# Layer norm whose inverse root moves from two ScalarE tables to a power on GpSimd

## The chip, the core and the metric

The kernel runs on one core of one Trainium2 chip. The metric is the device time of one execution in microseconds (us). A profiled execution also leaves a trace, in which every instruction has its engine, its line of the program, its start and its duration. The engines are TensorE (PE for matmuls, PEld for the loads of their weights), VectorE (DVE), ScalarE (ACT), GpSimd (POOL) and the queue engine SyncE (SP).

## The reference

A tower of small models is applied to 64 sequences of 45 tokens with 128 features, 2880 tokens in all: an LSTM, a Sinkhorn mixture of experts, a selective scan, a transformer block with experts, a long convolution, SwiGLU experts, a self-attention and another layer of experts. In front of every part stands a layer norm over the 128 features. The reference of it is short:

```python
def _layernorm(x, axis=-1, eps=1e-05):
    m = jnp.mean(x, axis=axis, keepdims=True)
    v = jnp.var(x, axis=axis, keepdims=True)
    return (x - m) / jnp.sqrt(v + eps)
```

All numbers are float32.

## The kernel before

Activations lie with the feature on the 128 partitions and the token in the free dimension, as `k.h`, `k.n` and `k.r` of shape 128 x 2880. Work over tokens goes in `NLC` = 6 chunks of `LC` = 480 columns. Since the mean runs over partitions, it is a matmul: `k.mean_w` is a 128 x 128 matrix that holds 1/128 everywhere, so one product gives the mean of every column on all partitions.

The program is a row of stages. Each is a `Core` with its own tiles and semaphores, and `block()` puts a barrier of all engines (line 77) ahead of it; a second one ends it (line 53). So nothing of a stage overlaps the next. Weights of the next stage are fetched by SP during its norm (`ahead`, line 195).

`layernorm` (line 173) is called 11 times, as ln1, ln2, ln3, ln3b, ln4, ln4a, ln4b, ln5, ln6, ln7 and ln8; the trace calls the ones with a number alone `ln`. It has four passes over the 6 chunks, with semaphores between the engines:

- Line 202, TensorE: the mean of each chunk into the PSUM tile `stat`. Line 211, VectorE: the centred values `xc` = source - mean, to SBUF.
- Line 229, ScalarE: the square of `xc` into `sq`. Line 205, TensorE: the mean of the squares, over `stat` again.
- Line 233, ScalarE: the logarithm of the variance plus eps. Line 237, ScalarE: the exponential of -1/2 times that. Two little calls (lines 226 and 235) bring in the function tables ahead of time.
- Line 216, VectorE: the product of `xc` and the inverse root. ln3b, ln4a and ln4b also scale and shift it (line 219), and ln3b adds it to `h` (line 222).

The two passes of line 233 and line 237 are loops that run one after the other, since a table load lies between them:

```python
                act.activation(sq[:, ts(i, LC)], stat[:, i, 0:LC], ACT.Ln, bias=k.eps[:, 0:1])
            act.drain()
            act.activation(root_table[:, 1:2], k.eps[:, 0:1], ACT.Exp)
            with act.Fori(0, NLC) as i:
                act.activation(sq[:, ts(i, LC)], sq[:, ts(i, LC)], ACT.Exp, scale=-0.5).then_inc(rooted, 1)
```

GpSimd has no part in the norm. It is otherwise used for indirect transfers, and for simple element-wise work: line 463 adds a 128 x 64 tile in the LSTM, line 592 multiplies a 128 x 360 tile by a mask in attention, and lines 595 and 1127 copy.

Of the kernel before, what the change touches and what calls it, by code (L numbers as in the profile page):

```python
# [10 lines left out]
ALU = mybir.AluOpType  # L11
ACT = mybir.ActivationFunctionType
AX_X = mybir.AxisListType.X

P = 128
# [4 lines left out]
NTOK = B * T  # L20
# [3 lines left out]
LC = 480  # L24
NLC = NTOK // LC
# [3 lines left out]
BANK = 512  # L29
# [3 lines left out]
def ts(i, n):  # L33
    return bass.ts(i, n)
# [46 lines left out]
def constants(nc, k):  # L81

    with Core(nc, "const") as c:
        zeroed = c.sem("zeroed")
        block = c.block()

        @block.gpsimd
        def _(pool):
            pool.memset(k.ident[:], 0.0).then_inc(zeroed, 1)
            pool.wait_ge(zeroed, 2)  # L90
            pool.affine_select(out=k.ident[:], in_=k.ident[:], compare_op=ALU.not_equal, fill=1.0, base=0,
                               pattern=[[-1, P]], channel_multiplier=1)

        @block.vector
        def _(dve):
            dve.memset(k.mean_w[:], 1.0 / P)
            dve.memset(k.ones[:], 1.0)
            dve.memset(k.eps[:], EPS)
            dve.memset(k.zeros[:], 0.0)


def patch_projection(nc, k, x, w, b):
# [70 lines left out]
def layernorm(nc, k, name, src, dst, gamma=None, beta=None, onto=None, ahead=()):  # L173

    with Core(nc, name) as c:
        xc = c.sb("xc", [P, NTOK])
        sq = c.sb("sq", [P, NTOK])
        stat = c.ps("stat", [P, NLC, BANK])  # L180
        root_table = c.sb("root_table", [P, 2])
        mean_done, centred, squared = c.sem("mean_done"), c.sem("centred"), c.sem("squared")
        var_done, rooted = c.sem("var_done"), c.sem("rooted")
        affine_in, ahead_in = c.sem("affine_in"), c.sem("ahead_in")
        if gamma is not None:
            gb = c.sb("gb", [P, 2])
        block = c.block()

        @block.sync
        def _(sp):  # L190
            if gamma is not None:
                sp.dma_start(gb[:, 0:1], gamma.rearrange("(d o) -> d o", o=1)).then_inc(affine_in, 16)
                sp.dma_start(gb[:, 1:2], beta.rearrange("(d o) -> d o", o=1)).then_inc(affine_in, 16)
            for weights, source in ahead:
                sp.dma_start(weights, source, allow_slow_non_contiguous=True).then_inc(ahead_in, 16)
            if ahead:
                sp.wait_ge(ahead_in, 16 * len(ahead) + 1)

        @block.tensor
        def _(pe):  # L200
            with pe.Fori(0, NLC) as i:
                pe.matmul(stat[:, i, 0:LC], k.mean_w[:], src[:, ts(i, LC)], start=True, stop=True).then_inc(mean_done, 1)
            with pe.Fori(0, NLC) as i:
                pe.wait_ge(squared, i + 2)
                pe.matmul(stat[:, i, 0:LC], k.mean_w[:], sq[:, ts(i, LC)], start=True, stop=True).then_inc(var_done, 1)

        @block.vector
        def _(dve):
            with dve.Fori(0, NLC) as i:
                dve.wait_ge(mean_done, i + 2)  # L210
                dve.tensor_tensor(xc[:, ts(i, LC)], src[:, ts(i, LC)], stat[:, i, 0:LC], ALU.subtract).then_inc(centred, 1)
            if gamma is not None:
                dve.wait_ge(affine_in, 33)
            with dve.Fori(0, NLC) as i:
                dve.wait_ge(rooted, i + 2)
                dve.tensor_tensor(dst[:, ts(i, LC)], xc[:, ts(i, LC)], sq[:, ts(i, LC)], ALU.mult)
                if gamma is not None:
                    dve.drain()
                    dve.tensor_scalar(dst[:, ts(i, LC)], dst[:, ts(i, LC)], gb[:, 0:1], gb[:, 1:2], ALU.mult, ALU.add)
                if onto is not None:  # L220
                    dve.drain()
                    dve.tensor_tensor(onto[:, ts(i, LC)], onto[:, ts(i, LC)], dst[:, ts(i, LC)], ALU.add)

        @block.scalar
        def _(act):
            act.activation(root_table[:, 0:1], k.eps[:, 0:1], ACT.Ln)  # L226
            with act.Fori(0, NLC) as i:
                act.wait_ge(centred, i + 2)
                act.activation(sq[:, ts(i, LC)], xc[:, ts(i, LC)], ACT.Square).then_inc(squared, 1)

            with act.Fori(0, NLC) as i:
                act.wait_ge(var_done, i + 2)
                act.activation(sq[:, ts(i, LC)], stat[:, i, 0:LC], ACT.Ln, bias=k.eps[:, 0:1])
            act.drain()
            act.activation(root_table[:, 1:2], k.eps[:, 0:1], ACT.Exp)
            with act.Fori(0, NLC) as i:
                act.activation(sq[:, ts(i, LC)], sq[:, ts(i, LC)], ACT.Exp, scale=-0.5).then_inc(rooted, 1)


def lstm(nc, k, W0, U0, b0, W1, U1, b1, slots):  # L240
# [229 lines left out]
def shared(nc, ctx):  # L470
    k = Shared()
    def sb(name, shape, dt=F32):
        return ctx.enter_context(nc.sbuf_tensor(name, shape, dt))
    k.h = sb("h", [P, NTOK])
    k.n = sb("n", [P, NTOK])
    k.r = sb("r", [P, NTOK])
    k.ident = sb("ident", [P, P])
    k.mean_w = sb("mean_w", [P, P])
    k.ones = sb("ones", [P, P])
    k.eps = sb("eps", [P, 1])  # L480
    k.zeros = sb("zeros", [P, P])
    k.lags = sb("lags", [P, T])
    return k
# [1240 lines left out]
def transformer_moe(nc, k, ln1_g, ln1_b, wq, wk, wv, wo, ln2_g, ln2_b, wr, w1, b1, w2, b2, slots_in, slots_out, cap, beside):  # L1724

    with Core(nc, "a1") as c:
        q, kk, v = c.sb("q", [P, NTOK]), c.sb("k", [P, NTOK]), c.sb("v", [P, NTOK])
        out = project(nc, k, "out1", [(k.n, wo, True)], k.r, onto_too=k.h)
        out_weights = next(out)
        behind(lambda w: layernorm(nc, k, "ln4a", k.n, k.r, ln1_g, ln1_b, ahead=w + out_weights),  # L1730
               project(nc, k, "qkv1", [(q, wq, False), (kk, wk, False), (v, wv, False)], k.r))
        attention(nc, k, "att1", q, kk, v, k.r, False)
        for _ in out:
            pass
    behind(lambda w: layernorm(nc, k, "ln4b", k.n, k.r, ln2_g, ln2_b, ahead=w),
           capacity_moe(nc, k, wr, w1, b1, w2, b2, slots_in, slots_out, 2, cap, beside))
# [857 lines left out]
def audio_tower(nc, a, tan, dft, out):  # L2594
# [9 lines left out]
    with ExitStack() as ctx:  # L2604
        k = shared(nc, ctx)
        constants(nc, k)
        patch_projection(nc, k, a["x"], a["L0_tok_W"], a["L0_tok_b"])
        norm = lambda name: lambda weights: layernorm(nc, k, name, k.h, k.n, ahead=weights)
        behind(norm("ln1"), lstm(nc, k, *[a["L0_attn_" + n] for n in ("W0", "U0", "b0", "W1", "U1", "b1")], slots_in))
        behind(norm("ln2"), sinkhorn_experts(nc, k, a["L0_ffn_gate_weight"], a["L0_ffn_experts"], gate_rows))  # L2610
        free_semaphores(nc, taken)
        behind(norm("ln3"), selective_scan(
            nc, k, *[a["L1_attn_" + n] for n in ("W_inT", "W_xT", "W_dt_aug", "b_dt", "A_log", "D_param", "W_outT")]))
        layernorm(nc, k, "ln3b", k.r, k.n, a["L1_attn_gamma"], a["L1_attn_beta"], onto=k.h)
        layernorm(nc, k, "ln4", k.h, k.n)
# [13 lines left out]
        behind(norm("ln8"), relu_moe(nc, k, a["L3_ffn_Wr"], a["L3_ffn_br"], a["L3_ffn_W"], a["L3_ffn_b2"], slots_in, slots_out3, out))
# [46 lines left out]
```

## Time and profile before

| | before |
|---|---|
| median of 3 runs | 2682.61 us (2672.71 to 2684.97) |
| the profiled execution, its own time | 2676.36 us |
| its span, first to last instruction | 2674.9 us |
| mean granted clock of TensorE, as a share of 2.4 GHz | 0.734 |
| busy: PE, DVE, ACT, POOL | 64%, 38%, 26%, 28% |

The span leaves out 1.5 us that lie around it. Busy shares are means over stages that have quite different limits.

### The profile page before, as it was taken

Reading aid. Unit: us, or ns where it says so; the run is one execution under the profiler, and the core shown is the slowest. Engines: PE = TensorE matmul, PEld = TensorE weight load, DVE = VectorE, ACT = ScalarE, POOL = GpSimd, SP = SyncE. Lnnn points to the kernel's source line nnn. Section 1 sums busy time; section 2 is a strip of 40 time slices with the busy share of each in tenths; the row PEclk is TensorE's granted clock in tenths of the full one; section 3 lists DMA queues with packets and bytes.
Section 4 is the critical chain, followed back from the end, with each engine's and each line's share of the span. In section 5 each row is a group of like instructions: output and inputs, shape, how many; then the busy total and the mean of one; then the engine's idle time right before and its main releaser. Section 6 shows DMA issues by size and latency. Waiting matters only on the chain. (4 is left out here: it accounts for less than half of the span.)

```text
span 2674.9 us, 39115 instructions
## 1 busy us (share of the span) xinstructions
PE 1720.8 (64%) x10679; PEld 1195.5 (45%) x10679; DVE 1012.7 (38%) x2657; ACT 682.5 (26%) x1604; POOL 737.4 (28%) x982
## 2 busy tenths in 40 slices
PE   6999635469955399925827702886000898995794
PEld 2444312236624399922506302885000345663783
DVE  2555466445434222266774401332222104553100
ACT  4455303423320044302200100332000542222041
POOL 1000000014303322271003774223775003320324
PEclk9999767688755599956955756998555996565587
DMA  2600032000020177610000114997111000000073
GB/s 100 196 1 1 9 134 74 5 0 0 0 47 20 52 215 227 195 41 11 1 0 25 44 46 138 337 347 233 44 44 43 16 0 1 0 0 0 22 261 100
DMA packets 211664, 202.58 MB, mean 76 GB/s; under 512 B 24745, under 2 KB 183852, under 8 KB 211231
## 3 DMA queue, kind: packets, MB, share of 16 engines
q1 hardware_dynamic: 152825, 123.72, 15.7%
q0 software_dynamic: 26368, 60.47, 7.0%
q10 hardware_dynamic: 32384, 17.37, 2.1%
q8 instruction: 38, 0.62, 0.1%
q14 instruction: 49, 0.40, 0.0%
HBM read 152.25 MB, written 50.10 MB: 76 GB/s over the span
## 5 line engine op out<-in xcount | busy, mean ns | idle before, releaser
L2177 POOL DMA_INDIRECT slots_in<-moe_xtok,moe_slot x168 | 176.0, 1047 | 220.8 <-DVEq L2253 168.9
L2504 POOL DMA_INDIRECT gather_got<-slots_out,moe_slot x168 | 182.1, 1084 | 84.8 <-issue 50.6
L2457 DVE COPY experts_xT<-experts_x_ps 128x512 f32<-128x512 f32 (+1 forms) x68 | 42.7, 629 | 344.8 <-PE experts_x_ps L2346 344.8
L2363 PE MATMUL experts_up_ps<-experts_xT,experts_w 128*128 128x128 f32 x1088 | 142.2, 286 | 33.1 <-DMA experts_w<-in_L_ffn_W 25.5
L592 POOL TENSOR_TENSOR att_km<-a_k,att_head_mask 128x360 f32<-128x360 f32 x128 | 98.8, 793 | 201.4 <-PE att_vT_ps L700 200.6
L2363 PEld LDWEIGHTS experts_up_ps<-experts_xT,experts_w 128*128 128x128 f32 x1088 | 131.5, 198 | 41.6 <-issue 18.0
L2517 PE MATMUL gather_back<-ident,gather_mix 120*128 120x120 f32 x24 | 6.4, 421 | 208.1 <-DVEq L2550 208.1
L226 ACT ACT_TABLE_LOAD x11 | 14.1, 1283 | 474.1 <-PEq L77 474.1
L2346 PE MATMUL experts_x_ps<-ident,experts_rows 128*128 128x128 f32 x240 | 39.1, 282 | 138.7 <-DMA experts_rows<-slots_in 138.7
L2301 POOL DMA_DIRECT2D experts_w<-in_L_ffn_W x120 | 65.0, 541 | 213.6 <-issue 213.6
L1585 PE MATMUL expert_y_ps<-expert_w,expert_hid 128*90 128x128 f32 x1024 | 123.5, 274 | 0.0
L712 PE MATMUL att_o_ps<-att_vT,att_pT 45*45 45x16 f32 x2048 | 119.2, 212 | 3.1 <-ACT att_pT L618 2.0
L712 PEld LDWEIGHTS att_o_ps<-att_vT,att_pT 45*45 45x45 f32 x2048 | 113.1, 157 | 15.4 <-issue 13.9
L1617 ACT ACTIVATE expert_hid<-expert_hid_ps,moe_b1T 128x180 f32<-128x180 f32 x256 | 84.3, 412 | 121.6 <-PE expert_hid_ps L1573 121.6
L1585 PEld LDWEIGHTS expert_y_ps<-expert_w,expert_hid 128*90 128x90 f32 x1024 | 114.3, 159 | 0.1
L2517 PEld LDWEIGHTS gather_back<-ident,gather_mix 120*128 120x128 f32 x24 | 4.1, 217 | 210.1 <-DVEq L2550 210.1
L698 PE MATMUL att_pT_ps<-ident,att_prob 109*45 109x109 f32 x512 | 84.3, 328 | 20.3 <-ACT att_prob L608 19.7
L1573 PE MATMUL expert_hid_ps<-expert_xT,expert_w 128*128 128x180 f32 x512 | 91.4, 323 | 2.2 <-DMA expert_w<-in_L_ffn_w 1.7
L2377 PE MATMUL experts_y_ps<-experts_w,experts_hid 128*128 128x128 f32 x672 | 92.1, 280 | 0.5 <-DVE experts_hid L2465 0.5
L2346 PEld LDWEIGHTS experts_x_ps<-ident,experts_rows 128*128 128x128 f32 x240 | 29.5, 146 | 139.8 <-DMA experts_rows<-slots_in 139.8
L1665 POOL DMA_DIRECT2D slots_out<-expert_y x64 | 43.8, 684 | 174.8 <-DVE expert_y L1640 174.8
L682 PE MATMUL att_sc<-att_km,att_qs 128*45 128x360 f32 x256 | 82.2, 737 | 11.9 <-POOLq L596 11.9
(465 smaller groups left out, 3795.1 us busy)
## 6 DMA issues: line engine op xcount, KB each, us to landing
expert_w<-in_L_ffn_w SPq DMA_DIRECT2D x128, 256.0 KB, 3.4
experts_w<-in_L_ffn_W SPq DMA_DIRECT2D x104, 192.0 KB, 4.8
experts_w<-in_L_ffn_W POOLq DMA_DIRECT2D x104, 192.0 KB, 5.2
slots_in<-zeros SPq DMA_DIRECT2D x1, 13312.0 KB, 49.7
experts_rows<-slots_in SPq DMA_DIRECT2D x52, 256.0 KB, 5.9
slots_out<-experts_y ACTq DMA_DIRECT2D x52, 256.0 KB, 4.9
sink_gates<-gate_rows SPq DMA_DIRECT2D x6, 1920.0 KB, 8.3
experts_w<-in_L_ffn_W POOLq DMA_DIRECT2D x16, 514.0 KB, 4.4
```

Of the source, the lines that this page charges most:

```text
L592: pool.tensor_tensor(km[p][:, s, :, :], kk[:, ts(2 * n + s, T)].unsqueeze(1).to_broadcast([P, HEADS, T]), head_mask[:].unsqueeze(2).to_bro ...
L682: mm = pe.matmul(sc[p][s * HALF:s * HALF + T, 0:HEADS * T], qs[p][:, s * T:(s + 1) * T], km[p][:, s, :, :].rearrange("k h t -> k (h t)"), ...
L698: pe.transpose(pT_ps[:, h, 0:ROWS], prob[p][:, h, :], k.ident[0:ROWS, 0:ROWS])
L712: mm = pe.matmul(o_ps[s * HALF:s * HALF + T, h * DH:(h + 1) * DH], pT[:, h, s * HALF:s * HALF + T], vT[:, s, h * DH:(h + 1) * DH], start=T ...
L1573: mm = pe.matmul(hid_ps[p][f // 2][:, (f % 2) * CAP:(f % 2 + 1) * CAP], w1[g][:, f * P:(f + 1) * P], xT[p][:], start=True, stop=True)
L1585: mm = pe.matmul(out, hid[p][:, f, s * HC:(s + 1) * HC], w2[g][:, f, :], start=(f == 0), stop=(f == HID - 1))
L1617: act.activation(hid[p][:, f, :], hid_ps[p][f // 2][:, (f % 2) * CAP:(f % 2 + 1) * CAP], ACT.Gelu_apprx_tanh, bias=b1T[:, f, ts(e, 1)])
L2177: pool.indirect_dma_start(out=slots_in, out_offset=bass.IndirectOffsetOnAxis(ap=s.slot[:, j, t:t + 1], axis=0), in_=s.xtok[:, j, :], in_of ...
L2346: mm = pe.transpose(x_ps[:, b * P:(b + 1) * P], rows[r][:, b, :], k.ident[:])
L2363: mm = pe.matmul(out, w[r][:, b, f * P:(f + 1) * P], xT[p][:, b * P:(b + 1) * P], start=True, stop=True)
L2377: mm = pe.matmul(out, hid[p][:, f, b * P:(b + 1) * P], w[r][:, b, at:at + P], start=(f == 0 and not relu), stop=(f == HID - 1))
L2504: pool.indirect_dma_start(out=got[i % 2][:, q, t, :], out_offset=None, in_=slots_out, in_offset=bass.IndirectOffsetOnAxis(ap=s.slot[:, QT ...
```

## The change

The norm gets another split of the work. A new matrix `k.centre` = identity - `mean_w` is made once in `constants`. With it TensorE gives the centred values directly, into six PSUM banks. ScalarE squares them from PSUM, TensorE takes the mean of the squares, ScalarE adds eps and writes the sum to SBUF with `Identity`, GpSimd raises it to the power -1/2 by a tensor_tensor with the ALU operation `pow` against a broadcast column of -0.5, and VectorE multiplies the centred values in PSUM with the result. All of it goes chunk by chunk, written out without loops. `sq`, `floor`, `root` and `var` have two buffers each. The lines at which the new instructions stand in the changed file are 204 (centre), 210 (variance), 225 (Identity), 231 (square), 244 (power) and 253 (product).

```diff
@@ constants
+            dve.wait_ge(ident_ready, 1)
+            dve.drain()
+            dve.tensor_tensor(k.centre[:], k.ident[:], k.mean_w[:], ALU.subtract)
@@ layernorm
         @block.tensor
         def _(pe):
-            with pe.Fori(0, NLC) as i:
-                pe.matmul(stat[:, i, 0:LC], k.mean_w[:], src[:, ts(i, LC)], start=True, stop=True).then_inc(mean_done, 1)
-            with pe.Fori(0, NLC) as i:
-                pe.wait_ge(squared, i + 2)
-                pe.matmul(stat[:, i, 0:LC], k.mean_w[:], sq[:, ts(i, LC)], start=True, stop=True).then_inc(var_done, 1)
+            def centre(i):
+                pe.matmul(xc[i][:, 0:LC], k.centre[:], src[:, i * LC:(i + 1) * LC], start=True, stop=True).then_inc(centred, 1)
+
+            def variance(i):
+                pe.wait_ge(squared, i + 1)
+                if i >= 2:
+                    pe.wait_ge(floored, i - 1)
+                pe.matmul(var[i % 2][:, 0:LC], k.mean_w[:], sq[i % 2][:], start=True, stop=True).then_inc(var_done, 1)
+
+            centre(0)
+            centre(1)
+            for i in range(NLC):
+                if i + 2 < NLC:
+                    centre(i + 2)
+                variance(i)
+
+        @block.scalar
+        def _(act):
+            def floor_variance(i):
+                act.wait_ge(var_done, i + 1)
+                if i >= 2:
+                    act.wait_ge(rooted, i - 1)
+                act.activation(floor[i % 2][:], var[i % 2][:, 0:LC], ACT.Identity, bias=k.eps[:, 0:1]).then_inc(floored, 1)
+
+            for i in range(NLC):
+                act.wait_ge(centred, i + 1)
+                if i >= 2:
+                    act.wait_ge(var_done, i - 1)
+                act.activation(sq[i % 2][:], xc[i][:, 0:LC], ACT.Square).then_inc(squared, 1)
+                if i >= 1:
+                    floor_variance(i - 1)
+            floor_variance(NLC - 1)
+
+        @block.gpsimd
+        def _(pool):
+            pool.memset(less_half[:], -0.5)
+            pool.drain()
+            for i in range(NLC):
+                pool.wait_ge(floored, i + 1)
+                if i >= 2:
+                    pool.wait_ge(scaled, i - 1)
+                pool.tensor_tensor(root[i % 2][:], floor[i % 2][:], less_half[:].to_broadcast([P, LC]), ALU.pow).then_inc(rooted, 1)
 
         @block.vector
         def _(dve):
-            with dve.Fori(0, NLC) as i:
-                dve.wait_ge(mean_done, i + 2)
-                dve.tensor_tensor(xc[:, ts(i, LC)], src[:, ts(i, LC)], stat[:, i, 0:LC], ALU.subtract).then_inc(centred, 1)
...
-            with dve.Fori(0, NLC) as i:
-                dve.wait_ge(rooted, i + 2)
-                dve.tensor_tensor(dst[:, ts(i, LC)], xc[:, ts(i, LC)], sq[:, ts(i, LC)], ALU.mult)
+            for i in range(NLC):
+                cols = slice(i * LC, (i + 1) * LC)
+                dve.wait_ge(rooted, i + 1)
+                dve.tensor_tensor(dst[:, cols], xc[i][:, 0:LC], root[i % 2][:], ALU.mult).then_inc(scaled, 1)
...
-        @block.scalar
-        def _(act):
-            act.activation(root_table[:, 0:1], k.eps[:, 0:1], ACT.Ln)
-            with act.Fori(0, NLC) as i:
-                act.wait_ge(centred, i + 2)
-                act.activation(sq[:, ts(i, LC)], xc[:, ts(i, LC)], ACT.Square).then_inc(squared, 1)
-
-            with act.Fori(0, NLC) as i:
-                act.wait_ge(var_done, i + 2)
-                act.activation(sq[:, ts(i, LC)], stat[:, i, 0:LC], ACT.Ln, bias=k.eps[:, 0:1])
-            act.drain()
-            act.activation(root_table[:, 1:2], k.eps[:, 0:1], ACT.Exp)
-            with act.Fori(0, NLC) as i:
-                act.activation(sq[:, ts(i, LC)], sq[:, ts(i, LC)], ACT.Exp, scale=-0.5).then_inc(rooted, 1)
```

Where instructions stood and stand, in ln1. First TensorE before; a row in a loop stands once, with the loop's own instructions around it:

```order
L201 UNCONDITIONAL_BRANCH
L201 ISA
L202 REGISTER_ALU
L202 MATMUL ln_stat<-h,mean_w 128x480
L201 REGISTER_ALU
L201 COMPARE_AND_BRANCH
L203 UNCONDITIONAL_BRANCH
L203 ISA
L205 ISA
L205 MATMUL ln_stat<-ln_sq,mean_w 128x480
```

TensorE after (`xc` is now in PSUM, `var` the mean of the squares):

```order
L204 MATMUL ln_xc<-h,centre 128x480 x3
L210 MATMUL ln_var<-ln_sq,mean_w 128x480
L204 MATMUL ln_xc<-h,centre 128x480
L210 MATMUL ln_var<-ln_sq,mean_w 128x480
L204 MATMUL ln_xc<-h,centre 128x480
L210 MATMUL ln_var<-ln_sq,mean_w 128x480
L204 MATMUL ln_xc<-h,centre 128x480
L210 MATMUL ln_var<-ln_sq,mean_w 128x480 x3
```

The six products of the variance have moved between the last three of the centring, and the first of them stands behind three of those.

GpSimd before, at the same place of the program; line 459 belongs to the LSTM, the stage after ln1:

```order
L91 AFFINE_SELECT ident<-ident 128x128
L53 UNCONDITIONAL_BRANCH
L456 UNCONDITIONAL_BRANCH
L459 COPY lstm_n_t<-n 128x45x8 x8
L463 ISA
```

GpSimd after:

```order
L91 AFFINE_SELECT ident<-ident 128x128
L53 UNCONDITIONAL_BRANCH
L236 UNCONDITIONAL_BRANCH
L238 MEMSET ln_less_half 128x1
L244 ISA
L244 TENSOR_TENSOR ln_root<-ln_floor,ln_less_half 128x480 x6
L53 UNCONDITIONAL_BRANCH
L478 UNCONDITIONAL_BRANCH
L481 COPY lstm_n_t<-n 128x45x8 x8
```

Six instructions of 480 columns now stand on GpSimd between the two barriers of every norm, where it had nothing.

## Rows read from the trace of the kernel before

**Rows 1.** The page: busy time, its share of the span, instructions

```profile
PE 1720.8 (64%) x10679; PEld 1195.5 (45%) x10679; DVE 1012.7 (38%) x2657; ACT 682.5 (26%) x1604; POOL 737.4 (28%) x982
```

**Rows 2.** Stretches of ln1, ln3b, ln8, and the sum of all eleven

```profile
core 0: us, PE busy (x) PEld busy (x) DVE busy (x) ACT busy (x) POOL busy (x), PEclk, DMA share, GB/s
32.27:48.71 16.44, 9.89 (x24) 4.44 (x24) 7.42 (x12) 12.76 (x22) 0.00 (x0) 0.96 0.48 167
...
479.12:506.67 27.55, 12.51 (x24) 5.54 (x24) 14.55 (x24) 12.77 (x22) 0.00 (x0) 0.69 0.00 0
...
2415.94:2434.26 18.32, 11.78 (x24) 5.24 (x24) 7.42 (x12) 12.78 (x22) 0.00 (x0) 0.78 0.00 0
sum 218.58, PE 128.79 PEld 56.98 DVE 96.33 ACT 140.51 POOL 0.00; mean PE 11.71 PEld 5.18 DVE 8.76 ACT 12.77 POOL 0.00
```

**Rows 3.** Timeline of ln8: start us, us, engine and line, [idle before <-releaser]

```profile
2415.53 1.28 ACT L226 ACT_TABLE_LOAD   x1 [4.86 <-PEq L77]
...
2415.94 6.95 PE L202 MATMUL ln_stat<-h,mean_w 128*128 x12 [5.53 <-PEq L77]
...
2418.16 0.66 DVE L211 TENSOR_TENSOR ln_xc<-h,ln_stat  x1 [3.67 <-PE ln_stat L202]
2418.95 0.60 ACT L229 ACTIVATE ln_sq<-ln_xc  x1 [1.92 <-DVE ln_xc L211]
2419.74 0.65 DVE L211 TENSOR_TENSOR ln_xc<-h,ln_stat  x1 [0.93 <-PE ln_stat L202]
...
2420.74 0.66 DVE L211 TENSOR_TENSOR ln_xc<-h,ln_stat  x1 [0.34 <-PE ln_stat L202]
...
2422.73 4.99 PE L205 MATMUL ln_stat<-ln_sq,mean_w 128*128 x12
...
2424.45 4.09 ACT L233 ACTIVATE ln_sq<-ln_stat,eps  x6
2428.59 1.28 ACT L235 ACT_TABLE_LOAD   x1
2429.89 0.20 ACT L235 ACTIVATE ln_root_table<-eps 128x1 f32<-128x1 f32 x1
2430.00 3.05 ACT L237 ACTIVATE ln_sq<-ln_sq  x6
2430.76 3.50 DVE L216 TENSOR_TENSOR n<-ln_xc,ln_sq  x6 [6.96 <-ACT ln_sq L237]
...
2437.75 1.76 PE L2046 MATMUL route_lt_ps<-n,route_wr 128*8 x2 [10.03 <-POOLq L2039]
```

**Rows 4.** Timeline of the last chunk on VectorE, in ln3b and in ln4a

```profile
504.61 0.65 DVE L216 TENSOR_TENSOR n<-ln3b_xc,ln3b_sq  x1
505.33 0.53 DVE L219 TENSOR_SCALAR n<-n,ln3b_gb  x1
506.01 0.66 DVE L222 TENSOR_TENSOR h<-h,n  x1
...
549.82 0.66 DVE L216 TENSOR_TENSOR r<-ln4a_xc,ln4a_sq  x1
550.55 0.53 DVE L219 TENSOR_SCALAR r<-r,ln4a_gb  x1
```

**Rows 5.** Groups of ScalarE in the norm: busy us, mean ns of one

```profile
L233 ACT ACTIVATE ln_sq<-ln_stat,eps x48 | 29.9, 657 | 2.9
L237 ACT ACTIVATE ln_sq<-ln_sq x48 | 24.4, 587 | 0.0
L235 ACT ACT_TABLE_LOAD x11 | 14.1, 1283 | 0.6
```

**Rows 6.** Element-wise work of GpSimd by line: durations ns min/median/max

```profile
L463 POOL TENSOR_TENSOR h<-h,lstm_h1T x45: 351/356/367, 77.0 to 288.9; 128x64 f32<-128x64 f32 x45
L592 POOL TENSOR_TENSOR att_km<-a_k,att_head_mask x128: 787/792/803, 578.1 to 2396.2; 128x360 f32<-128x360 f32 x128
L595 POOL COPY att_vs<-a_v x64: 251/265/269, 579.8 to 2397.1; 128x90 f32 x60, 128x90 f32<-128x90 f32 x4
L1127 POOL COPY r<-n x1: 2498/2498/2498, 441.3 to 441.3; 128x2752 f32<-128x2752 f32 x1
```

**Rows 7.** Timeline of the constants, and the first function of the scan

```profile
1.79 0.17 DVE L99 MEMSET zeros<- 128x128 f32 x1
1.85 0.28 POOL L91 TENSOR_SCALAR_AFFINE_SELECT ident<-ident 128x128 f32<-128x128 f32 x1 [0.25 <-POOL ident L89]
...
440.90 2.77 ACT L1079 ACTIVATE scan_logA<-scan_S 128x3072 f32<-128x3072 f32 x1 [1.83 <-PEq L77]
```

More of the change, by code:

```diff
@@ L83, in constants @@
     with Core(nc, "const") as c:
-        zeroed = c.sem("zeroed")
+        zeroed, ident_ready = c.sem0("zeroed"), c.sem0("ident_ready")
         block = c.block()
@@ L89, in _ @@
             pool.memset(k.ident[:], 0.0).then_inc(zeroed, 1)
-            pool.wait_ge(zeroed, 2)
+            pool.wait_ge(zeroed, 1)
             pool.affine_select(out=k.ident[:], in_=k.ident[:], compare_op=ALU.not_equal, fill=1.0, base=0,
-                               pattern=[[-1, P]], channel_multiplier=1)
+                               pattern=[[-1, P]], channel_multiplier=1).then_inc(ident_ready, 1)
         @block.vector
@@ L177, in layernorm @@
     with Core(nc, name) as c:
[L178 to L184, printed above, removed]
+        sq, root = [c.sb(f"sq{p}", [P, LC]) for p in range(2)], [c.sb(f"root{p}", [P, LC]) for p in range(2)]
+        xc = [c.ps(f"xc{i}", [P, BANK]) for i in range(NLC)]
+        var = [c.ps(f"var{p}", [P, BANK]) for p in range(2)]
+        centred, squared, var_done, floored, rooted, scaled = (
+            c.sem0(n) for n in ("centred", "squared", "var_done", "floored", "rooted", "scaled"))
+        floor, less_half = [c.sb(f"floor{p}", [P, LC]) for p in range(2)], c.sb("less_half", [P, 1])
+        affine_in, ahead_in = c.sem0("affine_in"), c.sem0("ahead_in")
         if gamma is not None:
@@ L196, in _ @@
             if ahead:
-                sp.wait_ge(ahead_in, 16 * len(ahead) + 1)
+                sp.wait_ge(ahead_in, 16 * len(ahead))
         @block.tensor
         def _(pe):
-            with pe.Fori(0, NLC) as i:
-                pe.matmul(stat[:, i, 0:LC], k.mean_w[:], src[:, ts(i, LC)], start=True, stop=True).then_inc(mean_done, 1)
-            with pe.Fori(0, NLC) as i:
-                pe.wait_ge(squared, i + 2)
-                pe.matmul(stat[:, i, 0:LC], k.mean_w[:], sq[:, ts(i, LC)], start=True, stop=True).then_inc(var_done, 1)
+            def centre(i):
+                pe.matmul(xc[i][:, 0:LC], k.centre[:], src[:, i * LC:(i + 1) * LC], start=True, stop=True).then_inc(centred, 1)
@@ L212, in _ @@
             if gamma is not None:
-                dve.wait_ge(affine_in, 33)
-            with dve.Fori(0, NLC) as i:
-                dve.wait_ge(rooted, i + 2)
-                dve.tensor_tensor(dst[:, ts(i, LC)], xc[:, ts(i, LC)], sq[:, ts(i, LC)], ALU.mult)
+                dve.wait_ge(affine_in, 32)
+            for i in range(NLC):
+                cols = slice(i * LC, (i + 1) * LC)
+                dve.wait_ge(rooted, i + 1)
+                dve.tensor_tensor(dst[:, cols], xc[i][:, 0:LC], root[i % 2][:], ALU.mult).then_inc(scaled, 1)
@@ L217, in _ @@
                 if gamma is not None:
                     dve.drain()
-                    dve.tensor_scalar(dst[:, ts(i, LC)], dst[:, ts(i, LC)], gb[:, 0:1], gb[:, 1:2], ALU.mult, ALU.add)
+                    dve.tensor_scalar(dst[:, cols], dst[:, cols], gb[:, 0:1], gb[:, 1:2], ALU.mult, ALU.add)
                 if onto is not None:
                     dve.drain()
-                    dve.tensor_tensor(onto[:, ts(i, LC)], onto[:, ts(i, LC)], dst[:, ts(i, LC)], ALU.add)
-        @block.scalar
@@ L225, in _ @@
-        def _(act):
-            act.activation(root_table[:, 0:1], k.eps[:, 0:1], ACT.Ln)
-            with act.Fori(0, NLC) as i:
-                act.wait_ge(centred, i + 2)
-                act.activation(sq[:, ts(i, LC)], xc[:, ts(i, LC)], ACT.Square).then_inc(squared, 1)
-            with act.Fori(0, NLC) as i:
-                act.wait_ge(var_done, i + 2)
-                act.activation(sq[:, ts(i, LC)], stat[:, i, 0:LC], ACT.Ln, bias=k.eps[:, 0:1])
-            act.drain()
-            act.activation(root_table[:, 1:2], k.eps[:, 0:1], ACT.Exp)
-            with act.Fori(0, NLC) as i:
-                act.activation(sq[:, ts(i, LC)], sq[:, ts(i, LC)], ACT.Exp, scale=-0.5).then_inc(rooted, 1)
+                    dve.tensor_tensor(onto[:, cols], onto[:, cols], dst[:, cols], ALU.add)
@@ L478, in shared @@
     k.mean_w = sb("mean_w", [P, P])
+    k.centre = sb("centre", [P, P])
     k.ones = sb("ones", [P, P])
```

## The prediction

> **What bounds the kernel now.** I read the page first. No engine is busy more than 64% of the span [rows 1], so the time is made of stages, and each has its own chain. Barriers close every norm off, so a norm costs what it lasts, and nothing of another stage can hide it. I then asked for the eleven norms as stretches of their own: together 218.58 us, 8.2% of the span, from 16.44 us (ln1) to 27.55 us (ln3b, which has two more VectorE passes), and GpSimd does nothing in any of them [rows 2]. Last I read the timeline of one, ln8, for its chain [rows 3]. The reader is to see four pieces. TensorE's centring takes 6.95 us, because its first chunks run at the lower of the two clocks: VectorE gets the first two chunks 1.58 us apart, against about 0.83 us for a chunk in the 4.99 us of the second pass. Then come the variance, then the logarithms in a pass of 4.09 us that ends behind it, the table load and its call (2428.59 to 2430.00, 1.41 us), and the exponentials. VectorE has waited 6.96 us by then and ends 3.50 us later.
>
> **What is removed.** All of the serial tail goes: logarithm pass, table load, exponential pass. The first table load (line 226) lies beside TensorE's first matmul [rows 3] and was worth nothing. The second (1.283 us, [rows 5]) was on the path. VectorE's centring goes too, 0.65 us a chunk, which was on the path only once, at the start.
>
> The Trainium skill (page "ScalarE: Activation LUTs", "Rules for kernel authors") budgets about 2.7 us for a switch of table set. By that figure the eleven exposed loads would be worth about 16 us more than the row gives. The trace has the duration, so the trace's is used.
>
> **What is added, and where it stands.** The new chain in a norm has a ramp, six powers and a tail. Everything before GpSimd is quick: TensorE needs two products of some 0.8 us per chunk, ScalarE two calls near 0.66 us (line 233 also reads a 480-column PSUM tile, [rows 5]), VectorE one of 0.65 us. If one power costs more than 1.6 us, GpSimd is the slowest member, and all the others wait for it through the two-deep buffers.
>
> Ramp, from ln8: the third centring product is complete 4.80 us after the first began (2420.74 - 2415.94, [rows 3]); the first variance stands behind it on TensorE, 0.8 us; the Identity call 0.66 us, and a hop between engines of 0.13 us each (VectorE ends 2418.82, ScalarE starts 2418.95). So the first power starts at about 6.5 us. The tail is a hop and VectorE's 0.65 us, 0.8 us. That gives 7.3 us + 6P, where P is one power. ln1 starts at the full clock and its ramp is 1.9 us shorter, so 5.4 us + 6P. ln3b ends with 1.4 us more (504.61 to 506.67 against 0.65), ln4a and ln4b with 0.6 us more each [rows 4]. Sum of eleven: 10 x 7.3 + 5.4 + 1.4 + 1.2 = 81.0 us + 66P.
>
> Elsewhere: the scan's first Exp (line 1079) found its table in place [rows 7] and now must load it, 1.28 us. The norm ln3b gains a load too, which lies beside the centring products as line 226 did. The subtraction in the constants waits for GpSimd's select, which ends at 2.13 us where VectorE ended at 1.96 us [rows 7]; with a drain and 0.2 us for itself it adds 0.4 us. The stage behind a norm gets no colder TensorE than before: in ln8 TensorE had been idle for 10.03 us, and the next matmul of 480 columns took 1.76 us [rows 3], the low clock already.
>
> So the time is 2676.36 - 218.58 + 81.0 + 1.7 = **2540.5 us + 66P**. It breaks even with the profiled execution at P = 2.06 us. That execution is 6 us below the median of the runs; the sum is against the execution.
>
> **The price of a power, from both sides.** The trace has no power. GpSimd's two-operand element-wise rows are 0.356 us for 64 columns and 0.792 us for 360 [rows 6]: 1.473 ns a column and 0.262 us fixed. Its copies, 0.265 us for 90 and 2.498 us for 2752 columns, give 0.839 ns. The lower bound is that a power is one more such operation: P = 0.262 + 480 x 1.473 ns = 0.97 us. For the same function ScalarE takes 0.657 + 0.587 = 1.24 us with two tables [rows 5]. Break-even is (2.06 - 0.262)/480 = 3.75 ns a column, only 2.5 multiplies.
>
> A float32 power is no single arithmetic step. Nothing in the program or in the trace supplies GpSimd with a table, so I take it to be worked out as 2 to the power y log2 x. My count of the arithmetic: some 30 steps for the logarithm (exponent and mantissa apart, a polynomial of eight or nine terms, a compensated product), 10 for the product with y in extra precision and its rounding, 15 for the exponential and its scaling, 15 for zero, negative, infinite and not-a-number operands. That is 70. The count is an estimate, and the largest choice here. Each step at the price of the nearest row that does arithmetic, the multiply's 1.473 ns, gives 103 ns a column and P = 49.8 us. Of the two candidate slopes I take the multiply's, since its row has two operands and an operation, as a step has. The upper end: steps that each need the result of the last may cost more than streaming ones. At twice the multiply, 60 of them give 177 ns and P = 85.1 us. The low end that I keep: only 30 steps, each at what the second operand and the multiply add to a copy (1.473 - 0.839 = 0.634 ns), 19 ns and P = 9.4 us.
>
> Forecast: 2540.5 + 66 x 49.8 = **5827 us**. It is slower by a factor of 2.2, by 66 powers and nothing else.
>
> **Rivals.**
> - Cheap power: `pow` costs as one operation, P = 0.97 us. Then TensorE's chain bounds the norm. In ln8 the last variance would end 11.8 us after the start (PE busy, [rows 2]); Identity, power, product and hops add 2.6 us, so 14.4 against 18.32 us. The same working saves 4 to 5 us in eight norms, 7 in ln4a and ln4b, 8 in ln3b, together about 55 us: 2623 us. For it: the form is a plain TENSOR_TENSOR as in [rows 6]. Against it: below 2.5 multiplies a column a power can't be made of polynomials. It decides at 2.06 us. Chance 0.04 (0.01 of it within 0.5%).
> - A short, well overlapped routine of 2.1 to 9.4 us: 2690 to 3160 us. Chance 0.06.
> - Overlapped steps, 70 at 0.634 ns, P = 21.6 us: 3964 us. Its band is 9.4 to 35 us, 3160 to 4850 us. Chance 0.22.
> - Chained steps: 55 that wait for one another, at twice the multiply's price, 162 ns, P = 78 us: 7692 us, band 6830 to 8160 us. Chance 0.20, and 0.08 beyond.
> - The forecast's own band, P from 35 to 65 us, 4850 to 6830 us, has 0.40.
>
> The Trainium skill bears on the last two mechanisms (page "GPSIMD Engine Reference", section "Performance pitfalls for Q7 kernels"): a dependent chain of fp32 costs 4 cycles a step and element, at the page's 1.2 GHz 3.3 ns. With 50 such steps it would be an estimated 80 us a power and 7830 us in all. Its section 3.1 gives about 3 operations a cycle to work that is not chained, by which 70 steps would be 9.6 us and the kernel 3175 us. No row tells which of the two a power is.
>
> That the change doesn't do what it says I exclude: the powers stand on GpSimd in every norm, between barriers, and VectorE waits for them.
>
> **How the numbers follow.** 0.5% is about what a measurement of this kernel can tell from no change. The bounds of the unknown price, 9.4 and 85 us, give 3160 and 8160 us; they leave out 0.04 + 0.06 below and 0.08 above, so 0.82 is held. The range is wide because all of it is one price that no row has; 66 of it are paid. Faster 0.03, same 0.01, slower 0.96.
>
> **What would show it.** The group of line 244 on GpSimd gives P at once. Each norm should last about 7 us + 6P, with GpSimd busy in nearly all of it; VectorE's products should wait for GpSimd and lie P apart; ScalarE should show 20 fewer table loads; GpSimd's busy time should rise by 66P. The ramp is wrong if the first power starts more than 1 us from 6.5 us. The prediction is wrong if P is far from 50 us, and wrong in sign if it is below 2.06 us.

## The result and the profile after

The changed kernel takes 7599.92 us (median of 3 runs, 7580.78 to 7601.89) against 2682.61 us. The ratio is 2.83, with a 95% interval from 2.826 to 2.840. It is slower, as forecast, and the time lies inside the range, but 1770 us above the forecast of 5827 us. The profiled execution is the one of 7580.78 us. Ratios, here and below, leave out runs in a second, slower state, which was met once: in the profiled one of the ten runs of the power by token.

First the page of the changed kernel: busy time by engine, three of the rows in 40 slices, and the two costliest groups of instructions. The row that answers to it is in [rows 1].

```profile
PE 1732.1 (23%) x10679; PEld 1191.2 (16%) x10679; DVE 974.5 (13%) x2592; ACT 616.4 (8%) x1496; POOL 5804.7 (77%) x1059
...
PE   1039003001000000081027500300438000492016
...
POOL 8961993997999999939962499699462799527973
PEclk6569556555555555585558755655569555765557
...
L244 POOL TENSOR_TENSOR ln_root<-ln_floor,ln_less_half 128x480 f32<-128x480 f32 x48 | 3686.2, 76818 | 48.7 <-ACT ln_floor L225 48.7
L253 DVE TENSOR_TENSOR n<-ln_xc,ln_root 128x480 f32<-128x480 f32 x48 | 31.6, 658 | 3720.4 <-POOL ln_root L244 3720.4
```

GpSimd went from 737 to 5805 us, by 5067 us, while no other engine changed by more than 70 us. One power of a 128 x 480 chunk takes 76.82 us. VectorE, which takes 0.658 us for its product, stood idle 3720 us for it in the eight norms that are called `ln`.

The norms as stretches, as in [rows 2]: the row of ln8 and the sum of the eleven.

```profile
core 0: us, PE busy (x) PEld busy (x) DVE busy (x) ACT busy (x) POOL busy (x), PEclk, DMA share, GB/s
...
6872.14:7340.42 468.28, 14.81 (x24) 5.78 (x24) 3.95 (x6) 6.95 (x12) 460.82 (x7) 0.51 0.00 0
sum 5148.27, PE 157.49 PEld 61.05 DVE 56.89 ACT 77.72 POOL 5069.04; mean PE 14.32 PEld 5.55 DVE 5.17 ACT 7.07 POOL 460.82
```

ln8 lasts 468.28 us in place of 18.32, and GpSimd is busy in 460.82 of them. Its start and its end in order of time, to be held against [rows 3]:

```profile
6872.14 5.14 PE L204 MATMUL ln_xc<-h,centre 128*128 128x480 f32 x6 [4.71 <-PEq L77]
...
6878.23 0.66 ACT L225 ACTIVATE ln_floor<-ln_var,eps 128x480 f32<-128x480 f32 x1 [1.94 <-PE ln_var L210]
...
6878.97 76.82 POOL L244 TENSOR_TENSOR ln_root<-ln_floor,ln_less_half 128x480 f32<-128x480 f32 x1 [6.77 <-ACT ln_floor L225]
...
7339.76 0.66 DVE L253 TENSOR_TENSOR n<-ln_xc,ln_root 128x480 f32<-128x480 f32 x1 [76.13 <-POOL ln_root L244]
```

The first power starts 6.83 us after the first product, and the last product of VectorE comes at once behind the last power. Everything between is six powers.

### The profile page after: what moved, and what is told of

Read it like the earlier page. It is cut to its first block and busy times, and to the rows that moved or that the text cites. A ratio compares the mean times of both kernels' runs of the same rounds, so it can differ in the third digit from the quotient of the medians.

```text
span 7579.3 us, 37190 instructions
## 1 busy us (share of the span) xinstructions
PE 1732.1 (23%) x10679; PEld 1191.2 (16%) x10679; DVE 974.5 (13%) x2592; ACT 616.4 (8%) x1496; POOL 5804.7 (77%) x1059
## 5 line engine op out<-in xcount | busy, mean ns | idle before, releaser
L244 POOL TENSOR_TENSOR ln_root<-ln_floor,ln_less_half 128x480 f32<-128x480 f32 x48 | 3686.2, 76818 | 48.7 <-ACT ln_floor L225 48.7
L253 DVE TENSOR_TENSOR n<-ln_xc,ln_root 128x480 f32<-128x480 f32 x48 | 31.6, 658 | 3720.4 <-POOL ln_root L244 3720.4
L244 POOL TENSOR_TENSOR ln3b_root<-ln3b_floor,ln3b_less_half 128x480 f32<-128x480 f32 x6 | 460.7, 76816 | 7.2 <-ACT ln3b_floor L225 7.2
L244 POOL TENSOR_TENSOR ln4a_root<-ln4a_floor,ln4a_less_half 128x480 f32<-128x480 f32 x6 | 460.7, 76818 | 6.7 <-ACT ln4a_floor L225 6.7
L244 POOL TENSOR_TENSOR ln4b_root<-ln4b_floor,ln4b_less_half 128x480 f32<-128x480 f32 x6 | 460.7, 76814 | 6.4 <-ACT ln4b_floor L225 6.4
L210 PE MATMUL ln_var<-ln_sq,mean_w 128*128 128x480 f32 x96 | 63.2, 748 | 1191.0 <-ACT ln_sq L231 1191.0
L225 ACT ACTIVATE ln_floor<-ln_var,eps 128x480 f32<-128x480 f32 x48 | 31.7, 661 | 2435.0 <-POOL ln_root L244 2419.2
L770 PE MATMUL qkv_hid_ps<-n,qkv_w 128*128 x144 | 68.3, 600 | 306.5 <-PEq L77 306.1
L204 PE MATMUL ln_xc<-h,centre 128*128 128x480 f32 x96 | 59.1, 738 | 326.1 <-PEq L77 326.1
L1969 PE MATMUL conv_acc<-n,conv_diag 128*128 128x495 f32 (+17 forms) x216 | 50.7, 396 | 305.8 <-ACT conv_diag L1962 305.8
```

The source lines that it names most:

```text
L204: pe.matmul(xc[i][:, 0:LC], k.centre[:], src[:, i * LC:(i + 1) * LC], start=True, stop=True).then_inc(centred, 1)
L210: pe.matmul(var[i % 2][:, 0:LC], k.mean_w[:], sq[i % 2][:], start=True, stop=True).then_inc(var_done, 1)
L244: pool.tensor_tensor(root[i % 2][:], floor[i % 2][:], less_half[:].to_broadcast([P, LC]), ALU.pow).then_inc(rooted, 1)
L770: pe.matmul(hid_ps[f % 2][:, 0:LC], w1[:, j, f, :], src[:, ts(i, LC)], start=True, stop=True).then_inc(hid_done, 1)
L1969: mm = pe.matmul(bank(i, b1 - b0)[:, :, lag:T], diag[n % DIAGS][:], by_seq(k.n[:])[:, b0:b1, 0:T - lag], start=(n == 0), stop=(n == len(pe ...
```

## The experiments

The kernel before ran again beside the experiments, and each ratio is to those runs: medians of 2678.80 us (17 runs) for the first four experiments, 2677.11 us (7 runs) for the price list and the eighty columns, and 2677.44 us (13 runs) for the power by token.

**The same chain with a cheap instruction.** Theory: the power's own duration is all of the loss. Rival: the chain of four engines is slow in itself. The kernel of this run leaves out the division by the standard deviation.

```diff
-                act.activation(floor[i % 2][:], var[i % 2][:, 0:LC], ACT.Identity, bias=k.eps[:, 0:1]).then_inc(floored, 1)
+                act.activation(floor[i % 2][:], var[i % 2][:, 0:LC], ACT.Identity, bias=k.ones[:, 0:1], scale=0.0).then_inc(floored, 1)
-            pool.memset(less_half[:], -0.5)
+            pool.memset(less_half[:], 1.0)
-                pool.tensor_tensor(root[i % 2][:], floor[i % 2][:], less_half[:].to_broadcast([P, LC]), ALU.pow).then_inc(rooted, 1)
+                pool.tensor_tensor(root[i % 2][:], floor[i % 2][:], less_half[:].to_broadcast([P, LC]), ALU.mult).then_inc(rooted, 1)
```

> The changed kernel with the power replaced by a multiply on GpSimd, same shape, same chain; the Identity call gives 1.0, so the division by the standard deviation is left out. Theory (the power's own duration is all of the loss): a GpSimd instruction takes about 0.97 us, each norm is bounded by TensorE and lasts 12.5 us (ln1), 14.5 us (most), 15 us (ln4a, ln4b), 19.5 us (ln3b), 164 us together, and the kernel takes 2597 to 2612 us. Rival (the chunk-by-chunk chain of four engines, its hops and its PSUM reads are slow in themselves, and the power only adds to it): norms of 18 us or more, and 2676 us or more.

Measured: 2618.74 us (6 runs, 2600.84 to 2633.58), ratio to before 0.978 (0.973 to 0.982). The instruction on GpSimd, by line and tile with its durations in ns:

```profile
L244 POOL TENSOR_TENSOR ln_root<-ln_floor,ln_less_half x48: 987/987/989, 35.2 to 2371.8; 128x480 f32<-128x480 f32 x48
```

It takes 0.987 us, where the rows of before had given 0.97. With it the kernel is 2.2% faster than before. The 4981 us between this median and that of the changed kernel belong to the ALU operation of 66 instructions. The theory holds and the rival falls. The time lies 7 us above the expected band, and the norms are longer than expected, 15.85 us (ln8) and 22.70 us (ln3b) against 14.5 and 19.5 (the columns are those of the stretches above):

```profile
463.09:485.79 22.70, 13.05 (x24) 5.49 (x24) 13.44 (x18) 8.09 (x13) 6.23 (x7) 0.73 0.01 0
...
2357.62:2373.47 15.85, 12.98 (x24) 5.45 (x24) 3.95 (x6) 6.85 (x12) 5.99 (x7) 0.82 0.01 0
```

In ln8 the first products stay at the lower clock longer: the granted clock is 0.50 over the first 4.4 us (2357.62 to 2362.00), where before it was 0.50 over the first 2.6 us and 0.59 over the next 1.5. In ln3b there is a second cause. The scale and shift of VectorE (line 256) takes up to 1.30 us beside a multiply of GpSimd, and 0.53 us without one:

```profile
477.20 1.30 DVE L256 TENSOR_SCALAR n<-n,ln3b_gb 128x480 f32<-128x480 f32 x1
477.25 0.99 POOL L244 TENSOR_TENSOR ln3b_root<-ln3b_floor,ln3b_less_half 128x480 f32<-128x480 f32 x1 [1.23 <-ACT ln3b_floor L225]
...
482.60 0.53 DVE L256 TENSOR_SCALAR n<-n,ln3b_gb 128x480 f32<-128x480 f32 x1
```

The addition to `h` (line 259) took 1.46 us once in place of 0.66. VectorE is so busy for 13.44 us in this ln3b, against 10.63 us in the kernel below that roots on ScalarE. The power doesn't do this: in the changed kernel line 256 takes 0.53 us in all six chunks of ln3b, in five of them beside a running power.

**Seven idle semaphores.** The rest of the changed kernel, outside the norms, is 25 us shorter than before (2431 against 2456 us). Part of it could be the barrier ahead of a norm, where GpSimd used to increment seven semaphores first.

```diff
         affine_in, ahead_in = c.sem0("affine_in"), c.sem0("ahead_in")
+        spare = [c.sem(f"spare{n}") for n in range(7)]
```

> As the multiply kernel, with seven unused semaphores per norm that GpSimd increments ahead of the barrier, as the norm of before did. Theory (part of the 25 us by which the rest of the kernel got shorter is that barrier: the gap ahead of a norm went from 1.48 to 0.64 us in ln1): 11 x 0.84 = 9 us more than the multiply kernel. Rival (the gap is something else, the order of code or the table load): no difference, within 2 us.

Measured: 2619.18 us (6 runs, 2606.36 to 2627.66) against 2618.74. The times don't tell 9 us from nothing, since the runs of one kernel spread over 20 to 30 us. The trace does: between the end of ln3b and the first product of ln4 lie 1.75 us before (506.67 to 508.42), 0.63 us in the multiply kernel (485.79 to 486.42) and 1.09 us here (488.01 to 489.10). So the semaphores account for 0.46 us of the 1.12, about 5 us over eleven norms, half of what I expected. Another 0.4 us is seen in [rows 3]: before, TensorE started 0.41 us behind ScalarE (2415.94 and 2415.53), with the branches and register instructions of its loop ahead of the product; without the loop, in the next kernel, it starts 0.04 us behind (2332.43 and 2332.39). The remaining 0.3 us stays open.

**The root in one ScalarE call.** The same chain without GpSimd. (Its line 225 is the root.)

```diff
-                act.activation(floor[i % 2][:], var[i % 2][:, 0:LC], ACT.Identity, bias=k.eps[:, 0:1]).then_inc(floored, 1)
+                act.activation(root[i % 2][:], var[i % 2][:, 0:LC], ACT.Abs_reciprocal_sqrt, bias=k.eps[:, 0:1]).then_inc(rooted, 1)
...
+            act.activation(table_call[:], k.eps[:, 0:1], ACT.Abs_reciprocal_sqrt)
...
-        @block.gpsimd
...
-                pool.tensor_tensor(root[i % 2][:], floor[i % 2][:], less_half[:].to_broadcast([P, LC]), ALU.pow).then_inc(rooted, 1)
```

> The changed kernel with Identity and power replaced by one ScalarE call, the absolute reciprocal square root, from PSUM, chunk by chunk; its table is brought in beside the first centring products. Theory (what the chain is worth if the root is cheap): norms of 11.3 us (ln1), 13.3 us (most), 18 us (ln3b), 150 us together; some eight table loads for Exp come back in the stages behind, 8 us exposed; 2590 us, faster than before by 3%. Rival (the loads that come back and the wait of VectorE on ScalarE eat it): 2650 us or more.

Measured: 2593.70 us (6 runs, 2587.47 to 2616.09), ratio to before 0.9715 (0.9674 to 0.9756). This version beats both kernels. Its ln8, the end of the norm in order of time, and the first call of the next stage:

```profile
2332.39 1.28 ACT L227 ACT_TABLE_LOAD   x1 [4.40 <-PEq L77]
2332.43 5.14 PE L204 MATMUL ln_xc<-h,centre 128*128 128x480 f32 x6 [4.71 <-PEq L77]
...
2344.62 1.07 PE L210 MATMUL ln_var<-ln_sq,mean_w 128*128 128x480 f32 x2 [0.41 <-ACT ln_sq L232]
...
2345.73 0.66 ACT L225 ACTIVATE ln_root<-ln_var,eps 128x480 f32<-128x480 f32 x1 [0.61 <-PE ln_var L210]
2346.42 0.66 DVE L244 TENSOR_TENSOR n<-ln_xc,ln_root 128x480 f32<-128x480 f32 x1 [0.62 <-ACT ln_root L225]
...
2348.86 1.28 ACT L2084 ACT_TABLE_LOAD   x1 [2.46 <-PEq L77]
```

The table load lies beside the first products, only one root and one product stand behind the last variance, and ln8 lasts 14.65 us against 18.32 [rows 2]. The load that the next stage now needs is there too (line 2084), but it costs nothing in this place: the first product of that stage waits for GpSimd, and starts 3.45 us behind the norm, where it was 3.49 us before.

The expected 2590 us was met, but its parts were not. The eleven norms take 159 us, not 150, against 218.6 before, and five loads came back, not eight. The norms give 59 of the 85 us between the medians and the gaps ahead of them 9. The profiled execution, the fastest of the six, is 89 us below that of before; in it 19 us more come from the attention stage, which moves between runs (below).

**Logarithms and exponentials again, centring kept on TensorE.** What is left if only the front half of the change is taken?

```diff
+                act.activation(root[i][:], var[i % 2][:, 0:LC], ACT.Ln, bias=k.eps[:, 0:1]).then_inc(floored, 1)
...
+            act.drain()
+            for i in range(NLC):
+                act.activation(root[i][:], root[i][:], ACT.Exp, scale=-0.5).then_inc(rooted, 1)
```

> TensorE centres and ScalarE squares from PSUM, as in the changed kernel, but the root by logarithm and exponential in two passes as before, with the table load between them. Theory (the serial tail behind the last variance is what the norm of before loses): norms stay within 1 us of before except for the barriers, 2640 to 2655 us. Rival (the centring on TensorE is what is worth something): norms 3 us shorter, 2620 us or less.

Measured: 2665.93 us (12 runs, 2655.57 to 2680.05), ratio 0.9964 (0.9940 to 0.9989). ln1 ends with this, where the multiply kernel and the root call have one or two calls:

```profile
42.39 0.66 ACT L223 ACTIVATE ln_root<-ln_var,eps 128x480 f32<-128x480 f32 x1 [0.61 <-PE ln_var L210]
43.12 1.28 ACT L236 ACT_TABLE_LOAD   x1
44.42 3.07 ACT L236 ACTIVATE ln_root<-ln_root 128x480 f32<-128x480 f32 x6
45.05 3.48 DVE L245 TENSOR_TENSOR n<-ln_xc,ln_root 128x480 f32<-128x480 f32 x6 [15.73 <-ACT ln_root L236]
```

The whole of ln1 as a stretch, first with the root in one call, then here:

```profile
31.86:43.83 11.97, 10.16 (x24) 4.36 (x24) 3.95 (x6) 8.14 (x14) 0.00 (x0) 1.00 0.67 230
```

```profile
31.78:48.53 16.75, 10.17 (x24) 4.36 (x24) 3.48 (x6) 12.50 (x21) 0.00 (x0) 0.86 0.48 164
```

The serial tail of table load, exponentials and six products is back, and with it ln1 lasts 16.75 us, against 16.44 before and 11.97 with one call, though TensorE does the same work (10.17 and 10.16 us busy). So the tail is what the norm of before loses, and the centring on TensorE brought nothing by itself: the eleven norms take 223.0 us here, 4 us more than before. The gain of 0.4% comes from elsewhere; the gaps ahead of the norms are 9 us shorter in sum. The median lies 11 us above the expected band. The profiled execution (2679.67 us) was one of the slowest, and beside the 4 us in its norms its attention stage took 9 us more than before (below); what holds the median up is not shown.

**A price list.** Ten instructions of GpSimd in the constants stage of the kernel before, each into a tile of its own, in one run (3002.77 us).

```diff
+            pool.tensor_tensor(t["w8"][:, 0:8], src[:, 0:8], less_half[:].to_broadcast([P, 8]), ALU.pow)
...
+            pool.tensor_tensor(t["few_parts"][0:16, 0:240], src[0:16, 0:240], less_half[0:16].to_broadcast([16, 240]), ALU.pow)
...
+            pool.tensor_tensor(t["spread"][:, 0:240], mixed[:, 0:240], less_half[:].to_broadcast([P, 240]), ALU.pow)
+            pool.tensor_tensor(t["times"][:, 0:480], src[:, 0:480], less_half[:].to_broadcast([P, 480]), ALU.mult)
```

> The kernel before, with ten GpSimd instructions added to the constants stage, each into a tile of its own: powers of 8, 64, 240 and 480 columns on 128 partitions, 240 columns on 64 and on 16 partitions, 240 columns with exponents 0.5 and 2.0, 240 columns over values from 1 to some 600, and one multiply of 480 columns. Theory (a software routine per column, with no part for the number of partitions): 0.160 us a column on a fixed 0.1 to 0.3 us, so 1.5, 10.4, 38.5 and 76.8 us; 38.5 us also on 64 and 16 partitions, for every exponent and for spread values; the multiply 0.97 us. Rival 1 (price by element): 19 us on 64 partitions, 5 us on 16. Rival 2 (special paths by value): an exponent of 2 or 0.5 is several times cheaper, or spread values dearer. Rival 3 (a fixed start, code that must be fetched): 8 columns take more than 5 us.

Measured, in order of time on GpSimd:

```profile
4.05 1.69 POOL L106 TENSOR_TENSOR const_w<-const_src,const_less_half 128x8 f32<-128x8 f32 x1 [0.15 <-issue]
5.72 10.52 POOL L107 TENSOR_TENSOR const_w<-const_src,const_less_half 128x64 f32<-128x64 f32 x1
16.21 38.60 POOL L108 TENSOR_TENSOR const_w<-const_src,const_less_half 128x240 f32<-128x240 f32 x1
54.79 76.81 POOL L109 TENSOR_TENSOR const_w<-const_src,const_less_half 128x480 f32<-128x480 f32 x1
131.57 38.59 POOL L110 TENSOR_TENSOR const_half_parts<-const_src,const_less_half 64x240 f32<-64x240 f32 x1
170.14 38.59 POOL L111 TENSOR_TENSOR const_few_parts<-const_src,const_less_half 16x240 f32<-16x240 f32 x1
208.70 38.59 POOL L112 TENSOR_TENSOR const_up_half<-const_src,const_half 128x240 f32<-128x240 f32 x1
247.27 38.59 POOL L113 TENSOR_TENSOR const_square<-const_src,const_two 128x240 f32<-128x240 f32 x1
285.83 38.59 POOL L114 TENSOR_TENSOR const_spread<-const_mixed,const_less_half 128x240 f32<-128x240 f32 x1
324.40 0.98 POOL L115 TENSOR_TENSOR const_times<-const_src,const_less_half 128x480 f32<-128x480 f32 x1
```

From 240 to 480 columns a power grows by 38.2 us, 159.2 ns a column, on a fixed 0.4 us (76.81 - 480 x 0.1592). The number of partitions doesn't enter (16 cost what 128 do), nor do the exponents tried (-0.5, 0.5 and 2), nor did the values in this test. All three rivals fall. The cost is by the column.

**Eighty columns.** Is the kernel's time then made of powers x columns?

```diff
-                act.activation(floor[i % 2][:], var[i % 2][:, 0:LC], ACT.Identity, bias=k.eps[:, 0:1]).then_inc(floored, 1)
+                act.activation(root[i % 2][:, 80:LC], var[i % 2][:, 80:LC], ACT.Abs_reciprocal_sqrt, bias=k.eps[:, 0:1]).then_inc(part_rooted, 1)
+                act.activation(floor[i % 2][:, 0:80], var[i % 2][:, 0:80], ACT.Identity, bias=k.eps[:, 0:1]).then_inc(floored, 1)
-                pool.tensor_tensor(root[i % 2][:], floor[i % 2][:], less_half[:].to_broadcast([P, LC]), ALU.pow).then_inc(rooted, 1)
+                pool.tensor_tensor(root[i % 2][:, 0:80], floor[i % 2][:, 0:80], less_half[:].to_broadcast([P, 80]), ALU.pow).then_inc(rooted, 1)
```

> The changed kernel with the power on 80 of the 480 columns of a chunk; ScalarE does the other 400 with its reciprocal square root. Theory (time follows powers x columns): a power takes 0.26 + 80 x 0.16 = 13.0 us, each norm 7 us + 6 x 13.0 us, and the kernel 2431 + 79 + 66 x 13.0 = 3370 us. Rival (a large fixed part): a power of over 20 us, 3830 us or more.

Measured: 3393.24 us (4 runs, 3392.26 to 3396.80), ratio 1.270 (1.264 to 1.276), 23 us from the expected 3370. The group of powers:

```profile
L246 POOL TENSOR_TENSOR ln_root<-ln_floor,ln_less_half 128x80 f32<-128x80 f32 x48 | 627.6, 13099 | 47.9 <-ACT ln_floor L227 47.9
```

13.10 us a power; 66 of them are 865 us. Measured from the multiply kernel, a sixth of the columns gives 0.16 of the loss (775 of 4981 us). Of the 23 us, 6 are in the norms (942.6 us against 937) and 17 in the attention stage (207.5 us against 190.5 in the changed kernel).

**The power by token.** In each column all 128 partitions of the variance hold the same number, so 127 of 128 powers are wasted, and by the price list partitions are free. So the variance is turned: a token is a partition, and a chunk is 120 x 4.

```diff
+                    mm = pe.matmul(var[0:TT, n:n + 1], sq[i % 2][:, j * TT:(j + 1) * TT], k.mean_w[:, 0:1], start=True, stop=True)
...
+                pe.matmul(wide(i)[:, 0:LC], k.ones[0:TT, :], diag[i % 2][:].rearrange("t j s -> t (j s)"), start=True, stop=True).then_inc(spread_done, 1)
...
+                pool.tensor_tensor(power[:, i * QT:(i + 1) * QT], floor[:, i * QT:(i + 1) * QT], less_half[0:TT].to_broadcast([TT, QT]), ALU.pow).then_inc(rooted, 1)
...
+                dve.tensor_tensor(diag[i % 2][:], k.ident[0:TT, 0:TT].unsqueeze(1).to_broadcast([TT, QT, TT]),
+                                  power[:, i * QT:(i + 1) * QT].unsqueeze(2).to_broadcast([TT, QT, TT]), ALU.mult).then_inc(diag_ready, 1)
```

> The changed kernel with the variance turned round, so that a token is a partition: four small products per chunk give it as 120 x 4, GpSimd raises these 4 columns to the power -1/2 (six powers of 4 columns a norm in place of six of 480), VectorE makes a diagonal block of it and TensorE spreads that over the partitions by a matrix of ones; ScalarE copies the result to SBUF. Theory (a power is paid by the column and all partitions are free): 0.4 + 4 x 0.159 = 1.04 us a power, GpSimd off the path; TensorE has some 3.2 us of work a chunk, so a norm takes 20 to 25 us and the kernel 2431 + 11 x 23 = 2685 us, between 2650 and 2720 us, near before and far from 7600 us. Rival (each power has a large start, or is paid by the element): GpSimd sets the norm again, over 2900 us.

Measured: 2691.78 us (10 runs, 2667.45 to 2708.43), ratio 1.0055 (1.0011 to 1.0098).

```profile
L265 POOL TENSOR_TENSOR ln_power<-ln_floor,ln_less_half 120x4 f32<-120x4 f32 x48 | 48.5, 1010 | 96.9 <-ACT ln_floor L238 96.9
L214 PE MATMUL ln_var<-mean_w,ln_sq 128*120 128x1 f32 x384 | 49.5, 250 | 0.0
```

And ln8 as a stretch:

```profile
2442.94:2466.29 23.35, 21.43 (x72) 11.44 (x72) 7.79 (x12) 7.80 (x18) 6.11 (x7) 0.72 0.01 1
```

A power is 1.01 us, and 4900 us of the loss are gone with all roots still raised on GpSimd. The four small products per chunk and the spreading cost TensorE more than the tail saved: it is busy for 21.43 of the 23.35 us of ln8, where it was 11.78 of 18.32 before [rows 2], and the eleven norms take 249 us against 218.6. The gaps ahead of them give 9 us back, and the kernel ends 0.55% behind the one before. It shows that the layout, not the power as such, made the change expensive; the ScalarE root is the better kernel.

## Why the prediction was right, and where its size was off

- **What bounds the kernel** was right: norms stand between barriers, and nothing hid a microsecond of what was put into them. The rest of the kernel stayed within 26 us while the norms grew by 4930 us.
- **The ramp** was right: 6.5 us from the first product to the first power in a cold norm, 4.6 us in ln1; measured 6.83 us in ln8, between 5.74 and 7.27 us in the ten norms behind ln1, and 4.24 us in ln1 (31.65 to 35.89).
- **The ledger** 81.0 us + 66P was right: with the measured P = 76.82 us it gives 5151 us, and the norms took 5148.27 us.
- **The price of a power** was the term that was mis-sized: "70 steps at 1.473 ns" gave 49.8 us; it is 76.82 us, 1.54 times as much. 159.2 ns a column is 108 steps at the multiply's price, or 70 at 2.27 ns. So the measured price lies outside the forecast's own band (35 to 65 us, chance 0.40) and in that of the chained steps (chance 0.20), whose 78 us and 7692 us came within 1.5% of the time. Choosing the multiply's price over the doubled one was the wrong pick. That the rival came so near is in part luck: its 55 steps and its factor of two were both guesses, and only their product was measured. Which of the two it is, more steps or dearer ones, no run here tells. The duration changed with neither values nor exponents, and that fits either kind of code, if it has no branches. It stays open. The Trainium skill's figure for a dependent chain ("GPSIMD Engine Reference", section "Performance pitfalls for Q7 kernels", 4 cycles a step at 1.2 GHz) gives an estimated 48 steps for 159.2 ns, near the 50 that I had put there. But the 50 was a guess as well, so this is no proof of the mechanism.
- **The range** held because it was wide, from 9.4 to 85.1 us a power. Both ends were built from counts and factors that no row gives, and only the doubled price at the upper end took in the measured one.
- **The rest of the sum** was 30 us too high (2540.5 against 7580.8 - 66 x 76.82 = 2510.7 us). 3 us of it are in the ramps and tails of the norms (78.2 against 81.0 us). 9 us are the gaps ahead of the norms, which I had left as they were: 0.46 us each by the semaphores, 0.4 us by TensorE's loop. 15 us are in the attention stage behind ln4a, whose instructions the change leaves alone. First before, then after, the stretch between ln4a and ln4b:

```profile
551.08:756.90 205.82, 172.29 (x1553) 109.67 (x1553) 100.42 (x220) 52.05 (x97) 62.91 (x131) 0.75 0.00 0
```

```profile
3231.46:3421.95 190.49, 156.88 (x1552) 100.20 (x1553) 100.25 (x220) 51.65 (x96) 62.81 (x132) 0.82 0.00 0
```

The instructions are the same ones; the mean granted clock is 0.75 before and 0.82 after. It was 0.75 and 204.72 us in the multiply kernel, 0.84 and 187.08 us with the ScalarE root, and 0.70 and 215.29 us with logarithms and exponentials. So this one stage moves by up to 28 us between profiled executions, and its time with its clock. Why it gets the one or the other clock no run here tells. Without any change of the kernel there is as much: of the 17 runs of the kernel before, the fastest (2662 us) had a mean granted clock of 0.739 and the slowest (2685 us) one of 0.729.
- **The table loads** were right in count: 10 in place of 30, with new ones at the scan's first Exp and in ln3b. The one in ln3b lies beside the centring products. The one in the scan, forecast at 1.28 us, can't be read by itself: the stretch from ln3 to ln3b takes 38.54 us against 38.83, with a shorter gap at its end.
- **The cheap-power rival** had its mechanism right: 2623 us was worked out and 2618.74 measured. But its parts cancel, which is luck: the norms saved 45.5 us (173.1 against 218.6 us), 10 us less than the 55 that I gave them, and the gaps ahead of them, 9 us shorter, made up for it.

## What to carry to other kernels

An ALU operation is not a price class: look for a row of that very operation before a shape is costed by its neighbours, and where none exists, time one instruction alone before building a pipeline on it. Where a value is the same on all partitions, an instruction that pays by the column can be fed it turned round, one value per partition; the turning has its own price. And in a chain of engines between barriers, what counts is what stands behind the last product of TensorE: in ln1, one call and one product (11.97 us) beat a table load and two passes (16.75 us), with the same work of TensorE ahead of them.

## What the runs showed of the hardware

GpSimd's power takes 0.4 us + 159.2 ns a column, whether 16, 64 or 128 partitions take part, and for exponents of -0.5, 0.5 and 2; it is 76.81 us for 480 columns, where a multiply of the same shape takes 0.98 us, a factor of 78. Beside a GpSimd multiply, VectorE's scale and shift of 128 x 480 took up to 1.30 us in place of 0.53; beside a power it took 0.53 us. ScalarE's absolute reciprocal square root reads 128 x 480 from PSUM in 0.66 us. A square from PSUM took ScalarE 0.563 us where the same function from SBUF took 0.603 us (lines 231 and 229). The granted clock of one stage of the same instructions was between 0.70 and 0.84 from kernel to kernel, and it took 215 to 187 us.
